# Scores before value products in each attention step of a fused transformer layer

### Which function is being tuned?

```python
x = L0_attn_hidden_states                      # (4, 4096, 1024)
x = x + attn(layernorm(x), Wqk, bqk, Wv, bv)   # softmax(mask(q k^T / 8)) v, heads of 64
x = x + ffn(layernorm(x), w1, w2, h1, h2, w3)
# ffn: h = silu(x w1) * (x w2); h = gelu(h h1); h = gelu(h h2); return h w3   (4096 hidden, ternary weights with scales)
```

### What does the change do?

Within a step, TensorE now issues the scores of the step first and then the value products of the step two back. It was the other way round.

```diff
             k = STEP_AT.get(s_)
             if k is None:
                 return
+            if steps[k][2]:
+                scores(k)
             if k >= 2 and steps[k - 2][2]:
                 value_sums(k - 2)
-            if steps[k][2]:
-                scores(k)
```

### What did one profiled run look like?

One profiled execution on the slowest core, in us unless ns is written; L12 is line 12 of the kernel. 1 busy time (PEld: TensorE's weight loads), 2 busy tenths in 40 slices (PEclk: granted clock), 3 DMA queues, 4 the chain that ended last, 5 costly groups with the idle time before them and its releaser, 6 DMA issues.

```text
span 3038.0 us, 67954 instructions; the slowest of 8 cores (3018.5 to 3038.0 us)
## 1 busy us (share of the span) xinstructions
PE 2901.7 (96%) x25218; PEld 2083.2 (69%) x25218; DVE 1155.6 (38%) x2888; ACT 1218.0 (40%) x1223; POOL 827.7 (27%) x652
## 2 busy tenths in 40 slices
PE   3789999999999999999999899999999999999999
PEld 1444554588888744788888644788788844888885
DVE  3555553322222255333333354333333355333334
ACT  2154533344444224455555245566666411111110
POOL 2798986978888500000000000000000000000000
PEclk8899999999999999999999999999999999999999
DMA  8778775599899953566676743466566452455555
GB/s 236 211 231 243 208 207 160 157 218 234 230 227 237 241 163 95 135 161 159 145 165 159 201 140 92 133 157 158 149 157 160 136 191 77 139 151 150 152 152 178
DMA packets 348415, 523.69 MB, mean 172 GB/s; under 512 B 30784, under 2 KB 164160, under 8 KB 347072
## 3 DMA queue, kind: packets, MB, share of 16 engines
q1 hardware_dynamic: 322752, 422.73, 53.3%
q0 software_dynamic: 20736, 75.51, 8.0%
q10 hardware_dynamic: 4608, 21.10, 2.1%
HBM read 443.59 MB, written 75.63 MB: 171 GB/s over the span
## 4 chain that ended last, share of the span: by engine, by line
PE 89%; DVE 2%; ACT 2%; SPq 2%; DMA 2%; issue 2%; POOL 1%; ACTq 1%; DVEq 0%; POOLq 0%
PE pf L1509 52%; PE pf L1528 14%; PE pf L1565 6%; PE psc L1433 5%; PE pav L1406 4%; PE pf L1492 4%; PE pf L1487 3%; DMA ring<-yc 1%; SPq L1182 1%; PE pt L1454 1%; ACT xn_tm L1955 1%; PE pn L1464 1%; ACTq L1975 0%; PE psc L1428 0%; DVE nb L1605 0%
## 5 line engine op out<-in xcount | busy, mean ns | idle before, releaser
L1509 PE MATMUL pf<-opnd,ring 128*128 128x256 bf16 x14336 | 1610.2, 273 | 8.2 <-POOL opnd L1349 6.4
L1509 PEld LDWEIGHTS pf<-opnd,ring 128*128 128x128 fp8e4 x14336 | 1385.5, 98 | 252.0 <-issue 92.1
L1930 ACT ACTIVATE ptb<-psc,mb 128x2048 bf16<-128x2048 f32 x192 | 377.7, 1967 | 300.1 <-PE psc L1433 299.1
L1528 PE MATMUL pf<-xn_fm,ring 128*128 128x512 bf16 x2048 | 454.3, 379 | 2.9 <-DVE th L1794 1.6
L1528 PEld LDWEIGHTS pf<-xn_fm,ring 128*128 128x128 fp8e4 x2048 | 194.7, 98 | 254.1 <-issue 28.6
L1935 ACT ACTIVATE ptb<-psc,mb 128x1024 bf16<-128x1024 f32 (+3 forms) x256 | 192.8, 791 | 218.5 <-PE psc L1433 211.0
L1565 PE MATMUL pf<-ring,opnd 128*128 128x512 fp8e4 x896 | 202.9, 387 | 22.1 <-DMA ring<-yc 20.9
L2040 ACT ACTIVATE opnd<-cc,c_sh 128x512 bf16<-128x512 f32 x128 | 92.4, 722 | 294.3 <-DVE cc L1838 293.2
L1406 PEld LDWEIGHTS pav<-vb,ptb 128*128 128x128 bf16 x4352 | 179.8, 98 | 39.8 <-issue 15.2
L1406 PE MATMUL pav<-vb,ptb 128*128 128x65 bf16 x4352 | 191.6, 194 | 9.9 <-DVE ptb L1656 5.7
L1492 PE MATMUL pf<-xn_fm,wqk_bf 128*128 128x256 bf16 (+1 forms) x1024 | 197.3, 341 | 2.1 <-DVE xn_fm L1611 2.1
(11 more groups left out here) (90 smaller groups left out, 2111.9 us busy)
## 6 DMA issues: line engine op xcount, KB each, us to landing
ring<-hc SPq DMA_DIRECT2D x512, 256.0 KB, 3.9
ring<-hq SPq DMA_DIRECT2D x384, 256.0 KB, 3.9
qin<-hq POOLq DMA_DIRECT2D x64, 512.0 KB, 8.0
hc<-qsum POOLq DMA_DIRECT2D x64, 512.0 KB, 5.9
ring<-w SPq DMA_DIRECT2D x128, 256.0 KB, 2.9
ring<-yc SPq DMA_DIRECT2D x64, 256.0 KB, 4.7
xbuf<-x_kv ACTq DMA_DIRECT2D x24, 512.0 KB, 9.4
ring<-yq SPq DMA_DIRECT2D x48, 256.0 KB, 4.1
```

The source lines that it names most:

```text
L1509: ins = g.matmul(pf[n % 3][:, 0:256], ring[r % NS][:, k * 128:(k + 1) * 128], opnd[:, slot(m, k), :], start=(k == 0), stop=(k == 15))
L1528: ins = g.matmul(pf[n % 3][:], ring[r % NS][:, (j * 8 + ic) * 128:(j * 8 + ic + 1) * 128], xn_fm0[:, ic, :], start=(ic == 0), stop=(ic == 7))
L1930: g.activation(buf[:], psc[:], AF.Exp, scale=0.125, bias=bias).then_inc(s_exp, 1)
```

### How fast was the old version?

| what | before |
|---|---|
| time, median of 3 runs | 3041.24 us |
| lowest run | 3038.21 us |
| profiled execution, time | 3039.51 us |
| profiled execution, span of its slowest core | 3038.0 us |
| TensorE (PE) busy | 2901.7 us, 96% |
| ScalarE (ACT) busy | 1218.0 us, 40% |
| VectorE (DVE) busy | 1155.6 us, 38% |
| chain that ended last, PE share | 89% |
| of it lines 1433 (scores) / 1406 (value products) | 5% / 4% |
| 1650 to 2414 us: PE / ACT / DVE busy | 745.91 / 416.25 / 271.96 us |

### Faster or slower?

The kernel needs nearly the same time, 0.32% less.

| | before | changed |
|---|---|---|
| median of 10 runs | 3039.72 us | 3030.86 us |
| lowest run | 3033.04 us | 3023.78 us |
| ratio to before, 95% interval | | 0.9968 [0.9956, 0.9979] |

The account below looks back on a forecast made before the run. TensorE, busy 96% of the span, was taken to bound the kernel. Waits shrinking by at most 7.6 us, growing by up to 5.9 us, and a switch of 7 us either way summed to about zero: 3040 us, between 3028 and 3054 us.

Parts of the forecast that it names:

- the sum of about zero: Shorter value-product waits (at most 7.6 us), longer score waits (up to 5.9 us) and switch cost (7 us either way) together.
- the plain cycle: TensorE's plain step: value products 0.59, scores 0.54, main product 3.47 us; claimed to be the same parts in another order.
- the distance from one score group to the next: On TensorE, score group end to next start: claimed to stay value products plus main product, about 4.1 us.
- the one between read-out and value products: Wait for the value sums' read-out: claimed to keep its distance, scores and main product lying between in both orders.
- the waits of value products shrink: Value products come 0.54 us later after the main product; 14 waits for mask, read-out or exponential shrink, at most 7.6 us.
- the waits of scores grow: Scores come 0.59 us earlier after the main product; where it holds ScalarE up, 10 waits grow, up to 5.9 us.
- the first term: Value products' waits for mask, read-out or exponential shrink, by at most 14 x 0.54, or 7.6 us.
- the switch between kinds of matmul: On TensorE, a guess: about 0.02 us cost or saving in each of 352 steps, 7 us either way.
- a third of the steps lose their slack: Strongest way to slower: ScalarE often behind main products, scores lose 0.59 us, 3110 us; chance 0.03 for over 2% slower.

### Why the prediction came out as it did

The prediction was 3040 us, between 3028 and 3054 us, and no change to speak of; measured were 3030.86 us against 3039.72 us, 0.32% faster (interval 0.21 to 0.44%). The time lies in the range, which is nearly three times as wide as the effect, but the sum of about zero was wrong, by one term.

The main cause of the gain: value products that come right behind the main product find their operands or their sums' bank late in 15 places, either because VectorE multiplies the causal mask in behind an eviction and operand sums, or because it has not yet read out the sums of the head before. The scores now run while they wait. With the new order in only the 80 steps of these two kinds the kernel took 0.9962 of the time of before, with it in all steps but these 1.0004. The waits for the mask fell from 5.7 to 1.6 us, and the slots that hold one or the other wait (a slot is the time from one main product to the next) are 7.3 us shorter in sum.

Point by point, in short words what the prediction held:

- That the plain cycle (value products, scores, main product) keeps its length: right. It took 4.58 us before and 4.59 us after. (The parts were put at 0.59, 0.54 and 3.47 us; in that cycle they are 0.58, 0.54 and 3.46 us.)
- That the distance from one score group to the next, and the one between read-out and value products, are kept, since the order is cyclic: right. In a wait that can be followed, one score group starts 2.87 us after the other in both orders; and with the new order in the steps outside the two kinds alone, span times granted clock moved by +1.3 us of 2983 (standard error 0.6).
- That the waits of value products shrink by at most 7.6 us (14 times 0.54 us): right in mechanism. The slots of value products that begin a head or have a mask became 7.3 us shorter, which is near the bound partly by chance: the estimate took 0.54 us off every wait, while single slots became 0.16 to 0.66 us shorter, in 15 places. A mask wait of 0.95 us kept 0.41 us. One of 0.86 us vanished without a gain, since the scores behind it wait for an exponential in any case: 1.9 us before and 2.7 us after.
- That the waits of scores grow by up to 5.9 us (10 times 0.59 us), as scores come earlier behind the main product: this is the step that failed. The growth was 1.0 to 1.5 us by slots; the two kinds of wait went from 7.2 and 4.8 us to 8.2 and 5.1 us on one core. The estimate charged each wait as if ScalarE were held up by the main product. The traces show another cause for the 7.2 us, five waits. Three of them, 6.3 us, are for an exponential that was itself released by the scores of the step before, in two of them behind ScalarE's load of an activation table (1.28 us). These earlier scores came forward too: from group to group it is 2.87, 4.15 and 4.15 us before, and 2.87, 4.15 and 4.16 us after. The other two, 0.47 us each, stand where ScalarE is indeed held up behind a main product, but in steps without value products, and stayed 0.47 us. Of the growth, 0.4 us is one new wait, 0.8 us is the mask wait of 0.86 us that passed to the scores behind it, and one wait became 0.2 us shorter. With the first term at 7.3 to 7.5 and this one at 1.0 to 1.5 us, the sum is a gain of about 6 us and not 1.7 us.
- That the switch between kinds of matmul costs or saves up to 7 us: it is nothing in sum. Attention slots became 10 to 16 ns longer, 3.1 us together, and the slots behind them 3.2 us shorter.
- That a third of the steps lose their slack and the time is 3110 us: not seen. Scores waited in 13 places after, where it had been 10.

Of the 8.3 us by which the mean core's span fell (3024.3 to 3016.0 us), 7.3 us are time at full clock and 0.9 us a smaller loss to the clock; about 6 us are found as waits in single slots, about 1 us is not located. (Span times clock is the time at full clock.) The clock was thus no cause of weight. That the waits themselves cost the time was shown from the other side too: with TensorE's order of before and the mask multiplied in one slot earlier, the mask waits vanished and the kernel took 0.9982 of its time. With scores first only where value products begin a head of the first group it took 0.9985.

### What carries over to other kernels?

On an engine that is busy 96% of the time, the few waits left are worth reading by name: if two neighbours in its order are independent, let the one go first whose data are ready. Elsewhere the order is worth nothing here: 268 swapped steps without such a wait moved the time by a factor of 1.0004 (0.9993 to 1.0015). In a cyclic order a swap leaves the distances between the same kind of work as they were; what shifts is the distance to the third kind, so only a wait whose releaser hangs on that third kind should grow. Where a wait is caused by an item's place in another engine's queue, moving that item removes all of the wait, where a swap covers only as much as the other work lasts (1.1 us against 0.65 us in four slots here). A wait is worth its length only if nothing behind it waits for something else: one mask wait of 0.86 us could be removed and the scores behind it waited that much longer.

### What did the runs show of the hardware?

TensorE's weight loads show 36 us less busy time after (2082.8 to 2047.0 us) with the same 25218 loads and an equal cycle of 4.6 us. One load of value products is recorded with 98 ns in both; what changed is how far the records overlap. The busy time of an engine part that overlaps another is no measure of what it costs. The Trainium skill (TensorE: Matmul & The Clock Gate, "Architectural detail: the array is 16× 32×32, not 1× 128×128") says that TensorE can pull weight loads ahead of matmuls in flight; the trace before agrees, with a load of value products that starts at 1890.27 us, 0.12 us before the first of their matmuls, while the main product is still at work.

The records show TensorE at 1.2 of its 2.4 GHz for 65 to 98 us of the span on the cores looked at (8 before, 4 after), 41 to 51 us of it in the first 184 us, and the place and number of these stretches differ from core to core of one run. A core's span at an equal program differs by up to 27 us (3001.6 to 3028.3 us after), three times the effect studied. Half clock makes about 17 us of this (65 against 98 us at half clock); another 10 us are waits for one weight transfer, `yc`, 6.2 us on the one core and 16.0 us on the other. Taking span times granted clock brought the standard error of the mean of before down from 0.7 to 0.4 us.
